# Transposes and products with V in runs of eight steps instead of four

**Trace summary.** How to read it: one execution, slowest core, us unless ns; L and a number is a source line. 1 busy time by engine, 2 the same in 40 slices (tenths; PEclk the granted TensorE clock), 3 DMA queues, 4 the chain that set the end, 5 groups by cost and what they waited for, 6 DMA issues and landing times.

```text
span 559.0 us, 11730 instructions
## 1 busy us (share of the span) xinstructions
PE 542.9 (97%) x4790; PEld 488.2 (87%) x4790; DVE 355.5 (64%) x529; ACT 264.1 (47%) x463; POOL 85.7 (15%) x91
## 2 busy tenths in 40 slices
PE   6999999999999999999999999999999999999997
PEld 6999978999978999879999876785789999999996
DVE  7546776456685547584557585457767676676643
ACT  3215476124585134683224683565545554445521
POOL 4300752000742001822000002122000000000000
PEclk8999999999999999999999999999999999999999
DMA  8689913297822497622396893040335454645201
GB/s 302 199 240 248 236 55 104 80 239 192 207 77 73 119 246 188 164 79 66 72 230 141 216 408 164 2 152 1 117 131 205 162 198 169 225 155 220 75 1 38
DMA packets 34633, 86.64 MB, mean 155 GB/s; under 512 B 5373, under 2 KB 12541, under 8 KB 30344
## 3 DMA queue, kind: packets, MB, share of 16 engines
q1 hardware_dynamic: 25322, 66.18, 40.0%
q10 hardware_dynamic: 9264, 19.79, 11.4%
HBM read 59.20 MB, written 1.59 MB: 109 GB/s over the span
## 4 chain that ended last, share of the span: by engine, by line
PE 84%; DVE 6%; issue 3%; ACT 3%; DMA 3%; ACTq 1%; SPq 0%; DVEq 0%
PE TP L578 30%; PE O L578 12%; PE TP L710 10%; PE S L578 9%; PE O L725 6%; PE S L684 5%; PE TP L584 3%; PE S L584 3%; DVE nmx L1259 2%; ACT c_hi L1013 1%; PE S L861 1%; PE O L584 1%; DVE c_lo L1220 1%; DMA wraw<-xwT 1%; DMA craw<-ctxT 1%
## 5 line engine op out<-in xcount | busy, mean ns | idle before, releaser
L1057 ACT ACTIVATE prob<-S,nmx 128x1024 f32<-128x1024 f32 x64 | 71.6, 1119 | 39.1 <-DVE nmx L1259 37.5
L1259 DVE TENSOR_REDUCE nmx<-S 128x1 f32<-128x1024 f32 x64 | 77.8, 1216 | 13.3 <-PE S L684 13.3
L578 PE MATMUL TP<-c_hi,w_hi 128*128 128x256 f32 x256 | 75.2, 294 | 4.3 <-DVE c_lo L1214 2.8
L578 PE MATMUL TP<-c_hi,w_lo 128*128 128x256 f32 x256 | 72.9, 285 | 0.0
L578 PE MATMUL TP<-c_lo,w_hi 128*128 128x256 f32 x256 | 72.9, 285 | 0.0
L710 PE MATMUL TP<-ident,prob 128*128 128x128 f32 x512 | 66.7, 276 | 0.0
L710 PEld LDWEIGHTS TP<-ident,prob 128*128 128x128 f32 x512 | 57.1, 140 | 9.0 <-issue 4.8
L1369 DVE TENSOR_TENSOR e_lo<-eraw,e_hi 128x2048 fp32r<-128x2048 f32 x27 | 61.7, 2284 | 3.3 <-ACT e_hi L1109 3.2
L1303 DVE COPY pt<-TP 128x512 f32<-128x512 f32 x64 | 43.8, 684 | 30.7 <-PE TP L710 30.2
L578 PE MATMUL TP<-x_hi,e_hi 128*128 128x256 f32 x208 | 58.7, 282 | 0.0
L578 PE MATMUL TP<-x_lo,e_hi 128*128 128x256 f32 x208 | 58.6, 282 | 0.0
(11 more groups left out here) (191 smaller groups left out, 1212.8 us busy)
## 6 DMA issues: line engine op xcount, KB each, us to landing
eraw<-w SPq DMA_DIRECT2D x27, 1024.0 KB, 4.8
kst<-pt SPq DMA_DIRECT2D x192, 128.0 KB, 3.5
craw<-ctxT ACTq DMA_DIRECT2D x29, 512.0 KB, 4.3
wraw<-xwT ACTq DMA_DIRECT2D x8, 512.0 KB, 5.3
craw<-ctxT SPq DMA_DIRECT2D x3, 512.0 KB, 8.2
qst<-q_parts SPq DMA_DIRECT2D x18, 64.0 KB, 2.9
prob<-xwT SPq DMA_DIRECT2D x1, 1024.0 KB, 9.0
q_parts<-prob SPq DMA_DIRECT2D x2, 512.0 KB, 3.3
```

The lines of the kernel that those rows point to most:

```text
L578: mm = nc.tensor.matmul(out_ap, l, r, start=(ic == 0 and n == 0), stop=(ic == IC - 1 and n == 2))
L1057: nc.scalar.activation(home(h), S[:, 2 * (u % 2):2 * (u % 2) + 2, :].rearrange("p n k -> p (n k)"), ACT.Exp, bias=nmx[one], accum_out=den[ ...
L1259: nc.vector.tensor_reduce(nmx[:, h // HPC, half, h % HPC:h % HPC + 1], S[:, 2 * (u % 2):2 * (u % 2) + 2, :].rearrange("p n k -> p (n k)"), ...
```

**Old kernel.**

| | before |
|---|---|
| median of three runs (lowest to highest) | 562.08 us (561.51 to 563.2) |
| profiled execution: its time, its span | 560.85 us, 559.0 us |
| TensorE products busy | 542.9 us (97%) |
| VectorE, ScalarE busy | 355.5 us (64%), 264.1 us (47%) |
| transposes of probabilities (L710) | 512, 66.7 us |
| exponential (L1057), maximum (L1259), mean of one | 1119 ns, 1216 ns |
| copy of a step of transposes, ScalarE (L1043), VectorE (L1303) | 586 ns, 684 ns |
| granted TensorE clock, mean | 0.997 of full |

**Computes.**

```python
q = _split_heads(x @ wq.T + bq) / np.sqrt(HEAD_DIM)
k = _split_heads(memory @ wk.T + bk)
v = _split_heads(memory @ wv.T + bv)
logit = jnp.einsum('bhqd,bhkd->bhqk', q, k)
...
weights = jax.nn.softmax(logit, axis=-1)
out = jnp.einsum('bhqk,bhkd->bhqd', weights, v)
out = out.transpose(0, 2, 1, 3).reshape(B, Sq, DIM)
return out @ wo.T + bo
```

**Patch.**

`pt` gets twelve places instead of eight. Transposes and products alternate in runs of eight steps (the first four transposes still stand among the projections). Exponentials 6 and 7, scores 7 and scores 8 move ahead: scores 7 before the last projection of values, scores 8 before transpose step 4. Scores 9 to 15 get new places, two of them (11 and 14) behind the products 7 and 15; exponentials 8, 11 and 14 stand inside a run of transposes, the others at a run's end. The steps of the softmax factors move back.

```diff
--- before.py
+++ after.py
@@ -63,15 +63,17 @@
 
 
 
-SCORES_AT = {4: 8, 6: 9, 9: 10, 11: 11, 13: 12, 15: 13, 17: 14, 19: 15}
-EXP_AT = {4: 7, 6: 8, 8: 9, 11: 10, 13: 11, 15: 12, 17: 13, 19: 14, 21: 15}
-
-FACTORS_AT = {21: (0,), 24: (1, 2, 3), 26: (4, 5, 6, 7, 8)}
+SCORES_AT = {8: 9, 11: 10, 17: 12, 19: 13, 23: 15}
+SCORES_BEHIND = {7: 11, 15: 14}
+EXPS_AT = {7: (8,), 11: (9, 10), 15: (11,), 19: (12, 13), 23: (14,), 27: (15,)}
+
+FACTORS_AT = {25: (0,), 27: (1, 2, 3), 28: (4, 5, 6, 7, 8)}
 
 LOAD_C_AT = {8: 3, 14: 4, 20: 5}
 TB = 3
 PTS = 2 * HPC
-PB = 8
+PB = 12
+RUN = 8
 KROWS = 3 * HD + 1
 WARM = 11
 WARM_ROWS = (5, 3)
@@ -135,7 +137,7 @@
         qst = sb("qst", [P, OC, HPC, T], F32R, att)
         kst = sb("kst", [P, OC, HPC, S2], F32R, att)
         v = sb("v", [P, KT, HS, HD], F32, att)
-        pt = sb("pt", [P, 2, PB // 2, BANK], F32, att)
+        pt = sb("pt", [P, PB // BSTEPS, BSTEPS, BANK], F32, att)
 
         nmx = sb("nmx", [P, OC, 2, HPC], F32, att)
         den = sb("den", [P, OC, 2, HPC], F32, att)
@@ -152,7 +154,7 @@
 
         def pt_of(g):
 
-            return pt[:, g % PB // (PB // 2), g % (PB // 2), :]
+            return pt[:, g % PB // BSTEPS, g % BSTEPS, :]
 
         fac_rep = prob[:, 0, 0:2 * UNITS * HD].rearrange("p (a i l d) -> p a i l d", a=PAIRS, i=2, l=2)
 
@@ -296,17 +298,19 @@
             out += [("K", 3), ("V", 2), ("K", 4), ("V", 3), ("S", 0), ("E", 0), ("K", 5), ("S", 1), ("E", 1),
                     ("V", 4), ("S", 2), ("E", 2), ("K", 6), ("S", 3), ("E", 3), ("K", 7), ("S", 4), ("E", 4), ("W", 0),
                     ("V", 5), ("C", 0), ("S", 5), ("E", 5), ("V", 6), ("C", 1), ("A", 0), ("A", 1), ("S", 6),
-                    ("A", 2), ("A", 3), ("V", 7), ("W", 1), ("C", 2), ("E", 6), ("S", 7)]
+                    ("A", 2), ("A", 3), ("E", 6), ("S", 7), ("E", 7), ("V", 7), ("W", 1), ("C", 2), ("S", 8)]
             for g in range(BSTEPS, STAGE_STEPS):
                 out += [("A", g)]
-                for what, at in (("S", SCORES_AT), ("E", EXP_AT)):
-                    out += [(what, at[g])] if g in at else []
+                out += [("S", SCORES_AT[g])] if g in SCORES_AT else []
+                out += [("E", u) for u in EXPS_AT.get(g, ())]
                 out += [("F", n) for n in FACTORS_AT.get(g, ())]
                 if s + 1 < STAGES and g in LOAD_C_AT:
                     out += [("load", LOAD_C_AT[g])]
-                if g % BSTEPS == BSTEPS - 1:
-                    out += [("O", n) for n in range(g - 2 * BSTEPS + 1, g - BSTEPS + 1)]
-            out += [("O", g) for g in range(STAGE_STEPS - BSTEPS, STAGE_STEPS)]
+                if (g - BSTEPS) % RUN == RUN - 1:
+                    for n in range(g - BSTEPS - RUN + 1, g - BSTEPS + 1):
+                        out += [("O", n)]
+                        out += [("S", SCORES_BEHIND[n])] if n in SCORES_BEHIND else []
+            out += [("O", g) for g in range(STAGE_STEPS - RUN, STAGE_STEPS)]
             return out + (ends if s + 1 == STAGES else [])
 
         def slot(s, c):
@@ -1034,10 +1038,12 @@
 
             def probabilities_out(s, g):
                 act.wait_ge(t_mm, s * STAGE_STEPS + g + 1)
-                if g in (0, PB // 2):
+                if g in (0, BSTEPS):
 
                     for k in range(HPC):
-                        act.wait_ge(k_stacked[k][g // (PB // 2)], KST * 2 * (s + 1))
+                        act.wait_ge(k_stacked[k][g // BSTEPS], KST * 2 * (s + 1))
+                if 2 * BSTEPS <= g < PB and s > 0:
+                    act.wait_ge(pv_mm, s * STAGE_STEPS)
                 if g >= PB:
                     act.wait_ge(pv_mm, s * STAGE_STEPS + g - PB + 1)
                 nc.scalar.copy(pt_of(g), TP[:, g % TB, :]).then_inc(pt_out[0], 1)
@@ -1295,9 +1301,11 @@
 
             def probabilities_out(s, g):
                 dve.wait_ge(t_mm, s * STAGE_STEPS + g + 1)
-                if g in (1, PB // 2 + 1):
+                if g in (1, BSTEPS + 1):
                     for k in range(HPC):
-                        dve.wait_ge(k_stacked[k][g // (PB // 2)], KST * 2 * (s + 1))
+                        dve.wait_ge(k_stacked[k][g // BSTEPS], KST * 2 * (s + 1))
+                if 2 * BSTEPS <= g < PB and s > 0:
+                    dve.wait_ge(pv_mm, s * STAGE_STEPS)
                 if g >= PB:
                     dve.wait_ge(pv_mm, s * STAGE_STEPS + g - PB + 1)
                 nc.vector.tensor_copy(pt_of(g), TP[:, g % TB, :]).then_inc(pt_out[1], 1)
```

**Forecast.** TensorE's own sequence and short gaps were taken to bound the attention stages. Savings of 1.1 + 0.8 + 0.8 less 0.5 give 2.2 us a stage, 8.8 us in four: 553.5 us, range 550 to 558.5.

**Outcome.** The kernel now needs 1.2% less time.

The changed kernel takes 555.73 us (median of six runs, 554.97 to 557.29); the kernel before takes 562.18 us (median of six). The ratio is 0.9883, with a 95% interval of 0.9871 to 0.9895: faster by 6.45 us.

What follows compares the result with a forecast made beforehand.

Steps and rivals of the forecast that it cites:

- TensorE's own order sets the time of a stage: Attention part of each of four stages: TensorE never idles long, so its own sequence and short gaps count; vector and scalar engines have slack.
- The early start is worth 0.8 us a stage: Start of each stage: scores 8 waited up to 0.9 us for exponential 6, now before V's last copy; 0.8 us goes.
- Three fewer pairs of changes, 0.37 us each, 1.1 us a stage: TensorE's changes between transposes and products: seven pairs a stage become four, removing 3 x 0.37 = 1.1 us.
- Products wait 0.19 us longer for a copy of transposes, of which half would go: Where scores are made: half of three copy waits goes; with the exponential waits 1.3 us, of which 0.8 us is taken.
- Waits of scores for exponentials within the groups, 0.24 us each, of which half would go: Second scores of a group: half of three 0.24 us waits goes, counted within the 0.8 us shared with the copy waits.
- Giving back: 0.15 us on each of three runs, 0.5 us: Runs of eight transposes: with three places, a 684 ns copy doesn't quite fit two steps (0.86 us); 0.5 us comes back.
- The strongest way to be wrong: Twelve inner runs: one copy behind an uncovered 1119 ns exponential stops the transposes; 13 us more, 566 us; slower given 0.06.

**Why the prediction was right, and where its sum was off.**

**The main cause.** The change made the kernel faster because exponentials 6 and 7 now run before the copy of the last values, in ScalarE's idle time, so that scores 8 no longer wait 1.12 us for exponential 6 in each of four stages. With this early start alone in the old kernel the time fell from 562.15 to 557.01 us, 5.1 of the 6.45 us; with it alone undone in the changed kernel the time rose from 555.73 to 561.28 us. Both runs move scores 7 and 8 as well; that the exponentials are what counts is read from the traces.

**The forecast.** 553.5 us, with 550 to 558.5 us, was forecast and 555.73 us measured: the direction and the range held, the gain was 1.68 us a stage by the trace instead of the 2.2 us foreseen. Two errors of opposite sign nearly cancelled, and that is luck: the early start brought 0.6 us a stage more than foreseen, and the stops of the transposes took 0.7 us more. The fewer changes brought 0.2 us less.

1. *TensorE's own order sets the time of a stage.* Right. Four times the stage's difference is 6.7 us against 6.45 us by the medians. The same sum holds for the old kernel with the early start alone (5.5 us by the trace, 5.1 us timed), for the changed kernel with three maxima taken over 128 of 1024 columns (8.6 and 8.7 us) and for the changed kernel with the old start (0.5 and 0.6 us).

2. *The early start is worth 0.8 us a stage.* Right in mechanism, too small: 1.38 us. The forecast took 0.8 us out of a wait of up to 0.9 us shown for the matmuls. The wait of the weight load ahead of it was 1.12 us, and the next scores had a wait of 0.21 us from the same late start, which went too.

3. *Three fewer pairs of changes, 0.37 us each, 1.1 us a stage.* Right as a count, a little too large as a price. Measured against the old kernel with the early start, the products with the change back behind them take 7.53 instead of 7.95 us a stage, 0.42 us less, and the changes in front of them about 0.45 us less (two fewer behind transposes at 0.17 us, one fewer behind scores at 0.11 us): about 0.9 us. The Trainium skill, "TensorEngine Tiling (Array Packing)", section Tiling Modes (Key Properties), says that a change of tiling mode drains TensorE. Here the products use a 128 x 32 tile and all else the full array, and the trace agrees: 0.17 to 0.20 us of idle weight load at a change. The page gives no duration.

4. *Products wait 0.19 us longer for a copy of transposes, of which half would go.* This was misread. Products behind transposes start after 0.17 us, products behind scores after 0.36 us, in the old and the changed kernel alike, and in the changed kernel with runs of four one such 0.37 us is put down to "issue", with no releaser at all. So it goes with the scores of 512 columns in front and not with the copy named. Nor is all of it a loss: from start to start the scores cost only some 0.11 us more in front of products than in front of transposes.

5. *Waits of scores for exponentials within the groups, 0.24 us each, of which half would go.* More went: all three, 0.72 us. For these and the waits of item 4 together the forecast had 0.8 us, so this term came out nearly right although half of it was misread.

6. *Giving back: 0.15 us on each of three runs, 0.5 us.* This is the term that was furthest off. The three stops cost 0.42, 0.44 and 0.36 us, 1.2 us a stage. The mechanism foreseen (three places, and a copy of 684 ns that doesn't fit into two steps of 0.43 us) fits what was left, and is about as large as said: with the maximum ahead of each run taken over 128 of 1024 columns, 0.17 us and 0.18 us of the first two stayed. The forecast left out the queue in front of the copy: the maximum of scores made right ahead of a run takes 1.23 us of VectorE and holds up the first copy behind it. Shortening three of them took 2.3 us off the kernel's time. The third stop hardly shrank (by 0.05 us): it stands on ScalarE, behind the copy of finished outputs (0.57 us), by the trace alone.

So the runs of eight with their new places bring only 31.35 - 31.05 = 0.30 us a stage on top of the early start: 0.9 us fewer changes and 0.7 us fewer waits, less 1.2 us of stops; these rounded terms leave 0.1 us unexplained.

**The strongest way to be wrong** was a copy behind an exponential in every run, 13 us in all. In the changed kernel, with products of 1.9 us between the runs, no exponential stops the transposes by the trace, though exponential 10 ends only 0.06 us before the first copy behind it. It does happen with runs of four: there a copy queues behind exponential 10 and the transposes stop for 0.82 us, later two queue behind exponential 13 and the copy of outputs and they stop for 0.89 us, and the kernel takes 564.11 us. The long run buys little by its fewer changes, but the new places of the exponentials depend on it.

**What to carry to other kernels.**

Look for an engine that idles while the instruction behind the one it waits for could already run: here one swap in ScalarE's order, with the scores that hang on it, was worth four fifths of the whole change. When work is moved from between short blocks into longer ones, price the queue of each copying engine at the block's start: whatever is issued right ahead of the block (a maximum, an output copy) delays the first copy, and with three places the producer stops after two more steps. Try the parts of such a change one at a time and also undone one at a time; a part can be worth little in one order and be what another part needs.

**What the hardware showed beyond expectation.**

- The idle time of the weight loads at a change to products in narrow tiles depends on what ran before: 0.17 us behind transposes of 128 columns, 0.36 us behind scores of 512 columns, whatever releaser the profile names. Most of the longer one would pass anyway: start to start, scores in front of products take 0.64 to 0.66 us against 0.54 to 0.58 us in front of transposes.
- Two executions of the same opening code had granted clocks of 0.88 and 0.79 in the first 14 us (full being 2.4 GHz, the other level 1.2 GHz), and their attention began 2.15 us apart, a third of the effect studied here. Medians and distances within a stage are what can be compared.
- A stop of TensorE for a full PSUM place can appear as "issue" in the weight loads: 0.44 us before the fifth of eight steps of transposes, which fell to 0.19 us when only VectorE's maximum was shortened. The matmul's own row names the copy (0.23 us), so both rows have to be read.
